# Six groups of scatters at the start of an expert stage, tied to other steps of TensorE

### What is the reference?

```python
order = jnp.argsort(flat_e)                       # assignments sorted by expert
rank = jnp.arange(A) - starts[se]
valid = rank < CAPACITY                           # 160 rows for each expert
buf = jnp.zeros((NUM_EXPERTS, CAPACITY, H)).at[se, rank].set(x[st], mode='drop')
h = jnp.einsum('ech,efh->ecf', buf, expert_w1)
x1, x2 = jnp.split(h, 2, axis=-1)
out = jnp.einsum('ecf,ehf->ech', x1 * jax.nn.silu(x2), expert_w2)
y = out[se, jnp.clip(rank, 0, CAPACITY - 1)]
y = jnp.where(valid[:, None], y * sw[:, None], 0.0)
combined = jnp.zeros((T, H)).at[st].add(y)
```

### Which lines change?

Only the steps that six groups wait for are others. Groups 2 and 3 are as before; the order of the groups, what they move, and every wait on them are as before.

```diff
         level(2, "h_mm", 1)
         level(3, "h_mm", 5)
-        level(4, "h_mm", 8)
-        level(5, "h_mm", 11)
-        held_level(6, "h_mm", 15)
-        level(6, "y_mm", 4)
-        held_level(7, "h_mm", 20)
-        level(7, "h_mm", 23)
+        level(4, "h_mm", 7)
+        level(5, "h_mm", 10)
+        held_level(6, "h_mm", 13)
+        level(6, "h_mm", 15)
+        held_level(7, "y_mm", 4)
+        level(7, "h_mm", 20)
```

### What does the profiler show before the change?

One profiled execution on the slowest core, in us unless ns is written; L12 is line 12 of the kernel. 1 busy time (PEld: TensorE's weight loads), 2 busy tenths in 40 slices (PEclk: granted clock), 3 DMA queues, 4 the chain that ended last, 5 costly groups with the idle time before them and its releaser, 6 DMA issues.

```text
span 1878.5 us, 36384 instructions
## 1 busy us (share of the span) xinstructions
PE 1827.2 (97%) x12428; PEld 1607.6 (86%) x12428; DVE 1230.8 (66%) x2454; ACT 955.1 (51%) x1789; POOL 946.2 (50%) x667
## 2 busy tenths in 40 slices
PE   7999999999999999999999999998999999999995
PEld 5888888888888888677788877898999999999994
DVE  8877777777777777566776668744555555555552
ACT  6656666666666665545453354333344444444341
POOL 5666566666666665025666656644323333323234
PEclk9999999999999999999999999999999999999998
DMA  6211111111111100302111012267889888898883
GB/s 228 68 38 38 34 34 37 34 35 36 37 34 46 43 31 21 130 20 69 46 47 46 16 30 63 69 207 233 289 280 289 290 286 263 289 290 285 285 281 85
DMA packets 141016, 234.08 MB, mean 125 GB/s; under 512 B 24756, under 2 KB 88971, under 8 KB 140816
## 3 DMA queue, kind: packets, MB, share of 16 engines
q1 hardware_dynamic: 116368, 220.50, 34.3%
q0 software_dynamic: 24576, 12.69, 4.6%
HBM read 194.58 MB, written 78.45 MB: 145 GB/s over the span
## 4 chain that ended last, share of the span: by engine, by line
PE 53%; DMA 3%; issue 2%; POOL 1%; DVE 1%; SPq 0%; ACT 0%; POOLq 0%; DVEq 0%; ACTq 0%
PE bank L85 26%; PE bank L1904 21%; PE bank L1169 4%; DMA out_rows<-c_y_rest,c_token_rest 2%; DMA c_w<-in_e1T 1%; PE bank L2126 1%; POOL out_rows L2078 1%; PE bank L1668 1%; POOL slots L1863 0%; DMA slots<-last_row,last_index 0%; PE bank L2137 0%; DVE b_h_low L1450 0%; SPq L1960 0%; DVE early L1547 0%; DVE c_y_rest L2045 0%
## 5 line engine op out<-in xcount | busy, mean ns | idle before, releaser
L1904 PE MATMUL bank<-c_xT,c_w 128*128 128x160 f32 x3072 | 431.1, 300 | 5.7 <-DMA c_w<-in_e1T 5.0
L1904 PEld LDWEIGHTS bank<-c_xT,c_w 128*128 128x128 f32 x3072 | 420.5, 190 | 7.1 <-DMA c_w<-in_e1T 6.0
L1863 POOL DMA_INDIRECT slots<-b_row,b_index x224 | 249.1, 1112 | 199.1 <-issue 117.9
L2078 POOL DMA_INDIRECT out_rows<-c_y,c_x x64 | 100.2, 1565 | 374.0 <-DMA out_rows<-c_y_rest,c_token_rest 220.2
L2026 DVE TENSOR_TENSOR c_gT<-bank,c_sil 128x480 f32<-128x480 f32 x128 | 84.2, 658 | 218.8 <-PE bank L1904 209.8
L1994 ACT CAST c_gTs_high<-c_gT 128x384 fp32r<-128x384 f32 x128 | 65.6, 513 | 137.5 <-DVE c_gT L2026 121.2
L1987 ACT ACTIVATE c_sil<-bank 128x480 f32<-128x480 f32 x128 | 73.0, 570 | 113.0 <-PE bank L1904 100.9
L2019 DVE TENSOR_TENSOR c_gTs_low<-c_gT,c_gTs_high 128x384 fp32r<-128x384 f32 x128 | 71.7, 560 | 74.6 <-ACT c_gTs_high L1994 64.1
L456 POOL TENSOR_TENSOR last_row<-last_row,a_e 128x256 f32<-128x256 f32 x33 | 54.4, 1649 | 125.7 <-DVE a_e L712 124.1
L85 PE MATMUL bank<-c_w2s_high,c_gTs_high 128*128 128x256 f32 x384 | 114.2, 297 | 0.9 <-DVE c_gTs_low L2019 0.9
L85 PE MATMUL bank<-c_w2s_high,c_gTs_low 128*128 128x256 f32 x384 | 107.1, 279 | 0.0
(11 more groups left out here) (329 smaller groups left out, 5455.4 us busy)
## 6 DMA issues: line engine op xcount, KB each, us to landing
c_w<-in_e1T SPq DMA_DIRECT2D x64, 1536.0 KB
c_w<-in_e2T SPq DMA_DIRECT2D x48, 768.0 KB
early<-in_e2T SPq DMA_DIRECT2D x16, 768.0 KB
slots<-a_fill SPq DMA_DIRECT2D x16, 642.0 KB
c_x<-slots SPq DMA_DIRECT2D x64, 160.5 KB
a_x_in<-in_x SPq DMA_DIRECT2D x32, 128.0 KB, 2.1
xT_tiles<-a_xT SPq DMA_DIRECT2D x32, 128.0 KB
swaT_tiles<-a_swaT SPq DMA_DIRECT2D x32, 128.0 KB
```

The source lines that it names most:

```text
L1863: pool.indirect_dma_start(out=T["slots"], out_offset=bass.IndirectOffsetOnAxis(ap=index[:, t, k:k + 1], axis=0), in_=row[:, t, :], in_offs ...
L1904: return nc.tensor.matmul(out, lhsT, rhs, start=first, stop=last, skip_group_check=True)
L2078: pool.indirect_dma_start(out=T["out"], out_offset=bass.IndirectOffsetOnAxis(ap=token, axis=0), in_=rows, in_offset=None, bounds_check=las ...
```

### How fast was the old version?

| | |
|---|---|
| time, median of 3 runs (range) | 1879.82 us (1879.34 to 1880.74) |
| time of the profiled execution, and its span | 1880.22 us, 1878.5 us |
| PE busy, share of the span | 1827.2 us, 97% |
| POOL busy | 946.2 us, 50% |
| mean DMA rate | 125 GB/s |
| chain that ended last | PE 53%, DMA 3%, issue 2%, POOL 1% |

### Faster or slower?

About level: a run takes 0.38% less time than it did.

The change takes the kernel from 1879.82 us (median of 7 runs, 1877.97 to 1886.24) to 1873.52 us (7 runs, 1869.74 to 1875.25). The ratio, formed from all fast runs of both kernels and not from the two medians, is 0.9962 with a 95% interval of 0.9951 to 0.9972, which is 7.1 us less (5.3 to 9.2 us) and puts the changed kernel at 1872.7 us. The medians differ by 6.3 us. 4.4 us were forecast, so the direction was right and the size too small.

What follows compares the result with a forecast made beforehand. TensorE was taken to bound the kernel from the first expert on. The terms 1.53 + 2.05 + 1.5 + 0.2 - 0.8 gave 4.5 us less, 1875.3 us; predicted was 1875.4 us, range 1872.8 to 1879.4 us.

Steps and rivals of the forecast that it cites:

- the gain comes from experts 6 and 7: TensorE at experts 6 and 7: loads leave sooner once scatters land sooner, so waits of 1.53 and 2.05 us go.
- The three waits of 1.53, 2.05 and 1.17 us: TensorE waiting for expert 6's weights, expert 7's tokens and expert 7's weights; the first two go, the third only partly.
- the granted clock: TensorE after the wait for expert 7's tokens: 0.57 over 4 us, costing about 1.5 us, which goes with that wait.
- expert 7's weights: Loads on SP: can't leave before TensorE frees their buffer, near 1287 us; about 1 of 1.17 us of wait stays.
- scatters that press on the load of expert 3's weights: Group 5 starts some 4.4 us sooner, inside that load; 0.8 us charged to TensorE's 1.61 us wait.
- The rival that each group costs its 1.6 us of transfer: Groups 4, 5, held 6, 6 each lay 1.6 us before weights needed at once: about 1882 us; slower's chance 0.08.
- the queue of final additions: Behind TensorE's chain, until about 1820 us: starts from TensorE's last results, so time saved early should reach the end.

### Why was the prediction right in direction and too small?

Main cause of the measured gain, 7.1 us (ratio 0.9962): the last four groups of scatters, two for expert 6 and two for expert 7. Moved alone they gave all of it (1872.45 us, ratio 0.9953); the two groups for experts 4 and 5 alone gave nothing (1879.87 us, ratio 0.9999). They work in two ways. SP can issue the loads of experts 6 and 7 3.3 to 5.6 us sooner, so that TensorE stops waiting there; and POOL is free 7 us sooner to begin the additions to the output. The first pays only together with the second: with the scatters in their new places and the first addition held back by 5.5 us, to 1.5 us before its old time, the kernel took 1880.71 us (ratio 0.9999), no gain at all.

- Step right: the gain comes from experts 6 and 7. The three waits of 1.53, 2.05 and 1.17 us are gone from the trace, and the granted clock stays at 1.00, where it was 0.57 over 4 us after the longest gap. The row after that gap shows the lower level: 0.50 granted (1.2 GHz) from the transposes at 1296.17 us until some time between 1299 and 1300 us, then 1.00 again (2.4 GHz), and the 24 matmuls in it took 4.71 instead of 3.53 us. With the transposes (0.96 instead of 0.54 us) that is 1.6 us, against 1.5 in the forecast.
- Terms mis-sized: for experts 6 to 8 the sum had 1.53 + 2.05 + 1.5 + 0.2 = 5.3 us, and TensorE gained 4.12 + 3.11 = 7.2 us there. Half of the difference is expert 7's weights: the forecast kept 1 of 1.17 us, since they can't leave before TensorE frees their buffer. They left at 1288.74 us, later than the 1287 us assumed, and still nothing waited, because they arrived within about 7.6 us, where the same load took 9.54 us before. What shortened it wasn't taken apart. The other half is restart, a term that the sum put at nothing: 48 matmuls in one piece take 6.79 us, in two pieces with a gap 3.53 + 3.53 = 7.06 us, so each of the two gaps before weights cost 0.27 us more than the wait in its row. The gap before the tokens cost 0.21 us more, and the clock 0.1 us.
- Term charged too high: 0.8 us was charged for scatters that press on the load of expert 3's weights. TensorE lost 0.23 us from expert 2 to 6. With 0.35 us after expert 8 the differences add up: 4.5 us of the sum, 1.0 for expert 7's weights, 0.9 for restarts and clock, 0.6 charged too much and 0.35 make the 7.35 us in the trace. With no waits between the eight groups, and scatters running almost nonstop over 46 us, TensorE waited for no weights whatever, and the kernel took 1868.48 us (ratio 0.9938). What delayed expert 3's weights before was SP's queue: they stand behind a wait for the group to land. The rival that each group costs its 1.6 us of transfer fell with the same kernel.
- Step that was missing: "the queue of final additions behind it starts from TensorE's last results, so time saved at the stage's beginning should reach the end". The additions are a loop, not a tail. Each waits for the one before it to land; SP loads expert n's tokens into the buffer that addition n - 8 reads; and expert n's first weights stand behind those tokens in SP's queue. In the trace of the changed kernel with its first addition held back by 5.5 us this chain reads: addition landing until 1297.74 us, tokens issued at 1297.90, weights at 1299.01, TensorE going on at 1306.92 us after 2.69 us of wait. The Trainium skill ("DMA: Bandwidth & Descriptors", section "Anatomy of one DMA — SWDGE (gpsimd) path") says that DMA engines don't wait on semaphores, and that such waits are made on the issuing sequencer. By that rule a load whose own condition is met still stands behind a neighbour's wait, and the trace agrees: expert 8's weights were issued 1.11 us after its tokens, once the addition had landed, at 1299.01 us. Their own condition was met at about 1294.8 us (an estimate: in the changed kernel, where its tokens had left 4.06 us before, they left 4.24 us after the start of expert 7's transposes, which is at 1290.57 us here).
- The saving reached the end only because the change moved the additions as far as TensorE. With the two groups for expert 6 moved alone, POOL was free no sooner (the last group still waited for the late count) and the kernel was slower than before, 1885.37 us (ratio 1.0024): TensorE got 0.76 us ahead, fell 2.30 us behind, with a wait of 1.52 us for expert 16's weights that stood behind an addition, and the additions ended another 3 us later. With the first addition 2.1 us later than in the changed kernel it took 1878.26 us (ratio 0.9994).

So the forecast took the waits as independent terms. The two groups for expert 7 alone gave 4.1 us (1876.19 us, ratio 0.9978), those for expert 6 alone cost 4.5 us, and the four together gave 8.8 us. Open stays why single executions with late additions differ so much (1876.16 to 1884.47 us for one kernel; only the fastest was profiled, and its trace shows 2.7 us of the loss), and what late additions would cost if weights and tokens had queues of their own. Putting the weights ahead of the tokens in the one queue was tried and took 2028.41 us, because tokens then stood behind the weights' wait for their buffer and came 2.4 us late for each of 43 experts.

### What carries over to other kernels?

Before pricing a wait that is moved, write down what stands behind it in each engine's order of issue, here the next expert's loads on SP and the first additions on POOL, and follow the loop once round: a chain that has almost the period of the bounding engine (here one addition in 9.1 to 10.3 us against 9.8 us for an expert on TensorE) need show no wait of that engine in the profile before, and took most of the gain back when it fell 2 us behind. Work that is held back so as not to disturb other transfers should be tried without any wait at all: here that gave 11.7 us against the 7.1 us of the six counts moved by hand. And halves of a change aren't terms of a sum, so the half that looks free can be slower than either whole kernel.

### What did the runs show of the hardware?

- 657 KB of scattered rows per group, eight groups almost back to back from 1226.60 to 1273 us, beside loads of 2.3 MB per expert: TensorE waited for no load. DMA shares of 1.02 to 1.04 stood in three stretches of 4 us in which TensorE was busy for all 4.00 us.
- An idle gap of 2.05 us was followed by a lowered clock (granted 0.50, 24 matmuls in 4.71 us instead of 3.53 us), and gaps of 1.99, 2.17 and 2.69 us too (mean 0.67 granted over 5.2 us). After gaps of 1.53 and 1.61 us it stayed at 1.00, and in one trace also after 1.91 and 2.27 us (3.52 us each, granted 1.00). So the length of the gap alone doesn't tell.
- A gap between two such groups of 24 matmuls cost 0.27 us more than its own length, at full clock (7.06 us for the two halves, 6.79 us in one piece).
- Additions to the output, each waiting for the one before, went once in 9.1 to 10.3 us while weights were loaded (263 to 292 GB/s on the page of the changed kernel), and once in 5.6 to 5.8 us at the end, without them.
- With the tokens behind the weights in one queue, and so behind the weights' wait for a free buffer, TensorE waited for the tokens of 43 experts, 2.4 us on average and 3.8 us at most. That is 104.8 of the 146 us (8%) that the kernel lost; the mean granted clock was 0.96 instead of 0.99.
